# Three more products of the matrix of means in each block of the layer norms

**Trace summary.** The page is one execution under the profiler, slowest core; times in us unless marked ns, Lnnn a source line. Parts: engine busy times, 40 slices in busy tenths (PEclk is TensorE's granted clock), DMA queues, the critical chain, the costliest instruction groups (busy, mean ns, idle before and its releaser), DMA issues. The chain is left out here.

```text
span 2459.2 us, 46576 instructions; the slowest of 8 cores (2441.7 to 2459.2 us)
## 1 busy us (share of the span) xinstructions
PE 2137.1 (87%) x16081; PEld 1334.6 (54%) x16081; DVE 1620.0 (66%) x4046; ACT 1371.6 (56%) x3073; POOL 889.8 (36%) x810
## 2 busy tenths in 40 slices
PE   4599999637999999999999999999486996799993
PEld 2477777335555555555555555555145554455542
DVE  4588888364777777777777777776134662678742
ACT  4288888312566666666666666666222452366661
POOL 1111211001566767666666666676202002100000
PEclk9799999756899999999999999999775896699995
DMA  5222222022111212021121202110303000121101
GB/s 156 64 45 44 50 43 47 8 45 58 22 39 53 52 40 66 13 69 36 53 52 40 66 16 79 26 53 13 102 6 68 1 1 16 19 31 30 26 20 27
DMA packets 100800, 104.22 MB, mean 42 GB/s; under 512 B 71140, under 2 KB 89286, under 8 KB 97302
## 3 DMA queue, kind: packets, MB, share of 16 engines
q1 hardware_dynamic: 100566, 101.24, 18.3%
HBM read 44.34 MB, written 26.63 MB: 29 GB/s over the span
## 5 line engine op out<-in xcount | busy, mean ns | idle before, releaser
L1549 DVE TENSOR_REDUCE a_part_max<-a_psM 128x1 f32<-128x448 f32 (+1 forms) x1600 | 985.0, 673 | 335.8 <-PE a_psM L1415 333.9
L1522 ACT ACTIVATE a_prob<-a_psS 128x448 f32<-128x448 f32 (+1 forms) x1800 | 820.7, 542 | 391.8 <-PE a_psS L1429 386.5
L1322 POOL TENSOR_TENSOR a_sums<-a_prob 128x448 f32<-128x448 f32 x672 | 769.5, 1164 | 369.1 <-ACT a_prob L1522 368.8
L1429 PE MATMUL a_psS<-a_QS,a_KS 97*128 97x448 f32 (+1 forms) x1800 | 675.6, 392 | 8.7 <-DMA a_QS<-a_neg 3.2
L1415 PE MATMUL a_psM<-a_KS,a_QS 96*128 96x448 f32 (+1 forms) x1792 | 658.1, 389 | 23.4 <-PEq L95 12.1
L1429 PEld LDWEIGHTS a_psS<-a_QS,a_KS 97*128 97x128 f32 x1800 | 339.2, 190 | 267.8 <-issue 130.9
L1444 PE MATMUL a_psO<-a_prob,a_V 128*32 128x448 f32 (+1 forms) x3456 | 397.5, 542 | 0.0
L1415 PEld LDWEIGHTS a_psM<-a_KS,a_QS 96*128 96x128 f32 (+1 forms) x1792 | 336.3, 192 | 107.3 <-DVE a_part_max L1549 61.8
L512 ACT ACTIVATE na_S<-na_S,na_low 112x280 f32<-112x280 f32 x448 | 223.6, 524 | 60.1 <-DVE na_low L544 57.6
L446 PE MATMUL na_psT<-ident,na_S 112*100 112x112 f32 (+1 forms) x1344 | 202.1, 262 | 16.2 <-ACT na_probT L500 13.0
L435 PE MATMUL na_psS<-na_KS,na_QS 128*112 128x280 f32 x448 | 170.3, 382 | 21.7 <-DMA na_KS<-scratch_na_qk 21.5
(11 more groups left out here) (287 smaller groups left out, 1779.2 us busy)
## 6 DMA issues: line engine op xcount, KB each, us to landing
scratch_a_part<-a_O SPq DMA_DIRECT2D x56, 224.0 KB
a_sides<-scratch_a_part SPq DMA_DIRECT2D x8, 1568.0 KB, 8.3
scratch_na_qk<-np_parts SPq DMA_DIRECT2D x14, 448.0 KB, 2.6
na_QS<-scratch_na_qk SPq DMA_DIRECT2D x64, 98.0 KB
na_KS<-scratch_na_qk SPq DMA_DIRECT2D x64, 98.0 KB
a_KS<-a_k_hi SPq DMA_DIRECT2D x16, 392.0 KB
a_QS<-a_q_hi SPq DMA_DIRECT2D x16, 392.0 KB
scratch_a_den<-a_D SPq DMA_DIRECT2D x224, 1.8 KB
```

The costliest lines, as they stand in the source:

```text
L1322: pool.tensor_tensor(sums[:, k % SUMS, :], prob[:, n % PROBS, :], prob[:, (n + 1) % PROBS, :], ALU.add).then_inc(paired, 1)
L1429: pe.matmul(psS[:, n % RING, 0:TB], KS[u % qk.bufs][r, P * c:P * (c + 1)], QS[u % qk.bufs][r, TB * s:TB * (s + 1)], start=True, stop=True) ...
L1522: act.activation(prob[:, n % PROBS, :], psS[:, n % RING, 0:TB], ACT.Exp, scale=scale).then_inc(exp_done, 1)
L1549: dve.tensor_reduce(part_max[0:QC, seg[0] % 2, at:at + len(pairs)], psM[0:QC, bank:bank + len(pairs), 0:KB], AX.X, ALU.max).then_inc(item_ ...
```

**Old kernel.**

| | before |
|---|---|
| time, median of 3 runs | 2616.47 us (2463.49 to 2633.2) |
| profiled execution, its own time | 2460.99 us |
| its span, slowest core | 2459.2 us (cores 2441.7 to 2459.2) |
| mean granted TensorE clock, that core | 0.906 |
| TensorE busy | 2137.1 us (87%) |
| VectorE busy | 1620.0 us (66%) |
| ScalarE busy | 1371.6 us (56%) |

**Task.**

```python
x = x + neighbourhood_attention(_gn(x))
x = triplet_gates(x)
t = _to_tokens(x)
t = t + _L2_attn_ref(_ln_t(t), ...)   # attention; two norms with gain and shift, gated feed-forward
t = t + _L2_ffn_ref(_ln_t(t), ...)    # mixture of experts, hidden width 256
t = t + _L3_attn_ref(_ln_t(t), ...)   # attention over the updated tokens
t = t + _L3_ffn_ref(_ln_t(t), ...)    # mixture of experts, hidden width 64

def _ln_t(v, eps=1e-05):
    m = jnp.mean(v, axis=-1, keepdims=True)
    s = jnp.var(v, axis=-1, keepdims=True)
    return (v - m) / jnp.sqrt(s + eps)
```

**Modification.** In `spread(j)`, ahead of the wait for the reciprocal of block j, TensorE now multiplies the matrix of means with itself three times, 128x128 by 128x128 in float32, into the bank of `pr` that the spreading products then overwrite. Nothing reads these results. The wait for that bank to be free, which stood behind the reciprocal's, now stands ahead of the new products. The rest is as it was.

```diff
             def spread(j):
+                if j >= P_BANKS:
+                    pe.wait_ge(scaled, j - P_BANKS + 1)
+
+                for _ in range(3):
+                    pe.matmul(pr[:, j % P_BANKS, 0:P], core.chan_mean[:], core.chan_mean[:], start=True, stop=True)
                 pe.wait_ge(rec_done, j + 1)
-                if j >= P_BANKS:
-
-                    pe.wait_ge(scaled, j - P_BANKS + 1)
                 for t in range(TILES):
                     for h in range(HALVES):
                         mm = pe.matmul(pr[rows(h), j % P_BANKS, QT * t:QT * t + QT],
```

More of the change, by code:

```diff
@@ L912, in spread @@
             def spread(j):
-                pe.wait_ge(rec_done, j + 1)
                 if j >= P_BANKS:
                     pe.wait_ge(scaled, j - P_BANKS + 1)
+                for _ in range(3):
+                    pe.matmul(pr[:, j % P_BANKS, 0:P], core.chan_mean[:], core.chan_mean[:], start=True, stop=True)
+                pe.wait_ge(rec_done, j + 1)
                 for t in range(TILES):
```

**Forecast.** The prediction took TensorE, busy almost without a break at half clock in the norms, as the bound. About 25 us of added products less some 5 us for the clock, counted from 2,460.99 and 2,463.49 us, gave 2,483 us, between 2,464 and 2,497.

**After the run.** Change in run time: +0.53%.

| | before | with the change |
|---|---|---|
| time, median of 10 runs | 2463.68 us | 2474.69 us |
| ratio | 1 | 1.0053 (95% interval 1.0034 to 1.0073) |
| profiled execution | 2460.99 us | 2473.54 us |

The ratio is worth about 13 us (0.0053 x 2463.68).

What follows compares the result with a forecast made beforehand.

Steps and rivals of the forecast that it cites:

- two terms of its sum: Whole kernel: about 25 us of added products in the norms, less some 5 us for a clock that may rise.
- 25 us of added products: All norms: 20 blocks at 1.26 us, 25.3 us; about 1 us off for clock, 1.3 us for two one-block norms.
- TensorE has no spare time in the four-block norms: Norm before the first mixture: TensorE busy almost without a break at half clock, so added products lengthen the norm.
- part of the wait for the reciprocal: Two one-block norms: they really wait 0.59 us for the reciprocal, so each grows by only 0.67 us, 1.3 us together.
- The price of a block: Each block of a four-block norm, half clock: three products of 128 columns at 0.42 us each, 1.26 us.
- the upper bound of 1.6: Each block's three products: weight loads, two in 0.55 us, could make the price 1.6 us.
- The clock's return: Norms: the added 128-column streams may hold or bring back full clock; some 5 us taken off for this happening in part.
- The strongest way to the other side: Four-block norms: full clock in each second half saves 5.5 us against 5 added; kernel about 2,460 us, no slower.

**Why the prediction was right in its direction and wrong in two terms of its sum.**

It said that the kernel would be slower by about 20 us (25 us of added products less 5 us that a higher clock gives back), 2,483 us, between 2,464 and 2,497. It took 2474.69 us, slower by 0.53%, about 13 us. That TensorE has no room for the products, and that their columns may hold the clock, held. But both terms were too small, by 8 and by 18 us. That these errors partly cancel, and the total lies as near as it does, is luck.

- **"TensorE has no spare time in the four-block norms": right.** A four-block norm at half clock was 17.67 us with TensorE busy for 17.06, and three 128x128 products a block made it 23.92 us with 23.31. The wait for a free bank, which the change put ahead of them, costs nothing: a norm with it and without the products took 17.67 us. In the one-block norms part of the wait for the reciprocal was filled, as predicted.
- **The price of a block, 1.26 us by columns: too low.** Measured at half clock it is 1.56 us (6.25 us over four blocks); the upper bound of 1.6 that the prediction took from the weight loads was the better figure. By columns a product is 0.42 us; the second and third of a block cost 0.43 each, and the first 0.71. With the same weights and two columns instead of 128 three products still cost 1.35 us, so leaving out nearly all the columns saved only 0.21. At full clock three products cost 0.85 us. The one-block norms became longer by 0.83 us each (7.96 against 7.13), not 0.67. By these the sum at half clock is 5 x 6.25 + 2 x 0.83 = 32.9 us, not 25.
- **The clock's return, "some 5 us": the step that failed most.** The seven norms together rose from 97.7 to 107.6 us (means of the eight cores, one execution each), so some 23 of the 32.9 us did not appear. **That is the main cause of the outcome: the added products cost TensorE time in every block, 32.9 us at half clock, and a clock that stood at full for more of the norms gave back about 23 of them.** The 23 us fall into three parts, each the 6.25 us of a norm less what it really became longer.
    - 7.0 us in the second norm with gain, where the clock is full at the start. Before, it fell inside the norm on every core; with the change it did not, and the norm took 14.41 us on all eight cores against 15.2 before. Its own products did this: with products only there and in the two four-block norms behind it, it took 14.41 us on seven cores of eight, and with products of the same weights that stream two columns the clock fell on all eight (18.8 us on the mean).
    - 8.6 us in the keys' norm of the last attention, which went from 16.9 to 14.5 us. Here its own products did not bring the clock up: with none inside, but three in the one-block norm ahead of it, it took 11.3 us, and with its own but none ahead 17.7. Two-column products in both norms brought the clock up as early as full ones, on all eight cores, and then it fell again inside the norm (20.0 us). So the columns did not raise the clock here; they only did not lose it. At full clock they cost 3.2 us in place of 6.25.
    - 7.4 us in the other three, at 560 and 1,795 us and ahead of the first mixture, where the clock differs from core to core. This part was not separated.

    With the same 66 products streaming only two columns the seven norms rose to 121.3 us, 23.6 more than before, of 5 x 5.40 + 2 x 0.62 = 28.2 us at half clock: there only 4.6 us came back, 18 less than with full columns.
- **The strongest way to the other side, full clock in the second half of every four-block norm and a kernel no slower than before:** it came in part. In the first mixture's norm five cores ran their last part at full clock (17.90 us), but the norm at 560 us still took 23.8 to 23.9 us on four of eight cores. So the kernel stayed slower.

The two levels seen here, 0.50 and 1.00, are those that the Trainium skill gives in "TensorE: Matmul & The Clock Gate", Part 1, The HAM clock gate; by it activity releases the throttle. The traces agree on the levels. They add that TensorE can be shown busy for 17.06 of 17.67 us and have 0.50 throughout, and that in the second norm with gain and in the keys' norm, in the same order of products, the clock stayed at full behind products of 128 columns and fell behind those of two.

The cost is not spread evenly. With the products only in the second norm with gain, the first mixture's and the keys' norm (36 of 66) the kernel took 0.9995 (0.9968 to 1.0021) of its time before, and these norms 49.7 us against 49.0. With one product a block instead of three it took 1.0015 (0.9995 to 1.0035).

**What to carry to other kernels.**

Idle-looking products that keep TensorE's clock up are not free where TensorE has no gap: at half clock three float32 128x128 products cost 1.56 us a block here, and a higher clock repaid about 23 of 33 us, not all. Price such a product by its weight loads as well as by its columns (1.35 us were left with two columns), and separately at either clock (0.85 us at full), since the same norm took 17.7 us at half clock and 11.2 at a mean of 0.86 without any change of code. Look for where the clock is already full and about to fall: there the products paid for themselves (15.2 to 14.4 us). In the two norms at 560 and 1,795 us they did not (17.1 to 20.6 and 17.4 to 22.3 us). And look at the stage behind as well: the keys' norm gained from what the norm ahead of it did, and would have gained more without products of its own (11.3 us against 14.5).

**What the runs showed that had not been expected.**

- A one-block norm can decide the clock of the next one. With three products in the norm of the queries (7.96 us instead of 7.13) the keys' norm behind it was at full clock early on all eight cores, even when it had no products itself (11.3 us against 16.9 before). Two-column products in both (7.75 us) brought the early rise on all eight cores too, though not its staying. One full product, which lengthened the norm of the queries by nothing (7.13), did not bring it on all cores (13.0 to 20.5 us). The traces point to the later start of what follows and not to the columns. The granted clock had last fallen to 0.50 between 12.5 and 14.1 us before the keys' norm began, a little differently on each core. In the three kernels that did not lengthen the queries' norm (before, one product, and products only in the other three norms), 24 cores in all, the clock rose 3.7 us into the keys' norm on just the three where that fall lay furthest back, 13.38 to 13.43 us; on the other 21 (12.5 to 13.36 us) it did not rise so early. In the three kernels with a longer queries' norm, which starts the keys' norm 0.6 to 0.8 us later, the fall lay 13.38 to 14.13 us back, and the clock rose early on all 24 cores. No run delayed the start by anything but products, so this is a reading of the traces and not an experiment. One of the three cores is core 0 of the kernel before, without any added product; its keys' norm, in the view of the stretches, took 11.48 us at a clock of 0.84:

```profile
2048.57:2060.05 11.48, 10.87 (x104) 8.06 (x104) 5.16 (x12) 2.96 (x8) 2.81 (x2) 0.84 0.15 35
```

- The first product of a block is dearer than the next ones: one lengthened a four-block norm at half clock by 2.83 us (20.50 - 17.67), two more by 3.42 (23.92 - 20.50), 0.71 us against 0.43 each. What the extra 0.28 us a block is was not separated.
